# Cross-attention and gated FFN on one core: the scale of the inverse softmax sum moved from VectorE to GpSimd

### What is the reference?

```python
def _L0_xattn_ref(hidden_states, cross_attention_states, attention_mask, ...):
    q = (hidden_states @ q_proj_w.T)...          # 32 heads of 128
    k = (cross_attention_states @ k_proj_w.T)... # 8 heads, each serves 4 query heads
    v = (cross_attention_states @ v_proj_w.T)...
    q = rmsnorm(q, q_norm_w)
    k = rmsnorm(k, k_norm_w)
    scores = jnp.einsum('bhqd,bhkd->bhqk', q, k) * scale + attention_mask
    attn = jax.nn.softmax(scores.astype(jnp.float32), axis=-1).astype(q.dtype)
    out = jnp.einsum('bhqk,bhkd->bhqd', attn, v)
    return out @ o_proj_w.T
...
x = x + _L0_xattn_ref(_layernorm(x), ctx_4096, mask, ...)
x = x + _L0_ffn_ref(_layernorm(x), ...)   # dense layer, zeroed where no cluster is hit
```

### Which lines change?

VectorE no longer multiplies the sum by 1/P_SCALE before the reciprocal. GpSimd multiplies the inverse by P_SCALE, 128 values, and after that, behind a wait on itself, multiplies the exponentials by it. VectorE's low part reads the inverse after GpSimd's high part has been signalled, as before.

```diff
             def inverse(i, h):
-                scaled = held(dve, i + 1)
                 dve.wait_ge(exp_ready, i + 1)
-                nc.vector.tensor_scalar(total[:, h:h + 1], total[:, h:h + 1], 1.0 / P_SCALE, None,
-                                        ALU.mult).then_inc(total_scaled, 1)
-                dve.wait_ge(total_scaled, scaled)
                 nc.vector.reciprocal(inv_total[:, h:h + 1], total[:, h:h + 1]).then_inc(inv_ready, 1)
...
                 pool.wait_ge(inv_ready, summed)
+                nc.gpsimd.tensor_scalar(inv_total[:, h:h + 1], inv_total[:, h:h + 1], P_SCALE, 1.0,
+                                        ALU.mult, ALU.mult).then_inc(inv_scaled, 1)
+                pool.wait_ge(consts_ready, 2)
+                pool.wait_ge(inv_scaled, summed)
                 nc.gpsimd.tensor_scalar(probs[:, h, HI], ring[:, h], inv_total[:, h:h + 1], 1.0,
                                         ALU.mult, ALU.mult).then_inc(p_hi, 1)
```

More of the change, by code:

```diff
@@ L193, in build @@
         scores_done, max_ready, exp_ready = sem("scores_done"), sem("max_ready"), sem("exp_ready")
-        total_scaled, inv_ready, p_hi, p_lo = sem("total_scaled"), sem("inv_ready"), sem("p_hi"), sem("p_lo")
+        inv_scaled, inv_ready, p_hi, p_lo = sem("inv_scaled"), sem("inv_ready"), sem("p_hi"), sem("p_lo")
         pT_landed = [[sem(f"pT_landed{b}_{h}") for h in range(R)] for b in range(2)]
```

### What does the profiler show before the change?

How to read it: one execution, slowest core, us unless ns; L and a number is a source line. 1 busy time by engine, 2 the same in 40 slices (tenths; PEclk the granted TensorE clock), 3 DMA queues, 4 the chain that set the end, 5 groups by cost and what they waited for, 6 DMA issues and landing times.

```text
span 521.0 us, 8810 instructions
## 1 busy us (share of the span) xinstructions
PE 470.3 (90%) x2245; PEld 216.3 (42%) x2245; DVE 419.4 (80%) x970; ACT 264.0 (51%) x562; POOL 251.3 (48%) x326
## 2 busy tenths in 40 slices
PE   4899999987899899989989998999999899966994
PEld 1355555543344344434434443443444344422451
DVE  5966664557788888888899888988888898898677
ACT  1344453355646654764575376458646654863210
POOL 6733332236453773566376446736553773555210
PEclk9999999988999999999999999999999999998898
DMA  8771020005566669576767757585666448545302
GB/s 273 290 249 75 0 81 0 2 1 117 125 138 127 137 111 179 102 159 113 148 118 142 163 101 152 110 161 116 146 142 120 81 90 171 102 81 101 66 17 82
DMA packets 148164, 61.07 MB, mean 117 GB/s; under 512 B 136816, under 2 KB 136944, under 8 KB 147504
## 3 DMA queue, kind: packets, MB, share of 16 engines
q1 hardware_dynamic: 148144, 60.84, 52.8%
HBM read 26.22 MB, written 1.05 MB: 52 GB/s over the span
## 4 chain that ended last, share of the span: by engine, by line
PE 46%; DVE 20%; POOL 14%; issue 14%; ACT 3%; POOLq 1%; DMA 1%; DVEq 1%; ACTq 0%; SPq 0%
PE o_proj L432 10%; POOL w_parts L1110 9%; PE scores L399 7%; DVE stage L918 6%; PE scores L297 6%; PE q_proj L386 6%; PE o_proj L297 4%; POOL stage L1165 4%; PE pv L297 3%; PE pv L415 3%; DVE ring L913 3%; DVE w_parts L746 2%; DVE acc L929 2%; PE q_turn L303 2%; PE q_proj L297 1%
## 5 line engine op out<-in xcount | busy, mean ns | idle before, releaser
L1165 POOL TENSOR_SCALAR stage<-ring,inv_total 128x512 f16<-128x512 f32 x128 | 88.5, 692 | 172.6 <-DVE inv_total L906 172.6
L652 ACT ACTIVATE ring<-ring,neg_max 128x512 f32<-128x512 f32 x128 | 92.3, 721 | 154.7 <-DVE neg_max L913 154.1
L918 DVE SCALAR_TENSOR_TENSOR stage<-ring,inv_total,stage 128x512 f16<-128x512 f32 x128 | 122.3, 956 | 4.2 <-POOL stage L1165 3.8
L913 DVE CUSTOM_DVE_ANT_0 ring<-scores,mask 128x512 f32<-128x512 f32 x128 | 88.0, 687 | 35.8 <-PE scores L399 33.1
L399 PE MATMUL scores<-kT,qT 128*128 (+1 forms) x384 | 104.2, 382 | 2.1 <-DVE normed L766 2.1
L432 PE MATMUL o_proj<-w_parts,attnT 128*128 128x512 f16 x384 | 93.3, 390 | 12.6 <-POOL w_parts L1110 6.6
L415 PE MATMUL pv<-ctx_mem,vals 128*128 128x512 f16 x384 | 93.0, 379 | 0.0
L386 PE MATMUL q_proj<-w_parts,xT 128*128 128x512 f16 x348 | 83.6, 382 | 10.3 <-POOL w_parts L1110 10.2
L1110 POOL TENSOR_TENSOR w_parts<-stage,w_parts 128x512 f16<-128x512 f32 (+1 forms) x68 | 85.4, 1266 | 0.6 <-issue 0.5
L432 PEld LDWEIGHTS o_proj<-w_parts,attnT 128*128 128x128 f16 x384 | 37.1, 100 | 64.0 <-POOL w_parts L1110 12.7
L415 PEld LDWEIGHTS pv<-ctx_mem,vals 128*128 (+1 forms) x384 | 37.6, 98 | 45.1
(11 more groups left out here) (93 smaller groups left out, 501.5 us busy)
## 6 DMA issues: line engine op xcount, KB each, us to landing
stage<-in_wo SPq DMA_DIRECT2D x28, 256.0 KB, 3.7
stage<-in_wq SPq DMA_DIRECT2D x24, 256.0 KB, 3.3
stage<-in_wk SPq DMA_DIRECT2D x8, 256.0 KB, 5.9
stage<-in_wq SPq DMA_DIRECT2D x2, 1024.0 KB, 8.5
ctx_mem<-stage SPq DMA_TRANSPOSE x128, 3.1
stage<-in_wv SPq DMA_DIRECT2D x4, 256.0 KB, 6.1
ring<-in_wv SPq DMA_DIRECT2D x4, 256.0 KB, 7.0
acc<-in_x SPq DMA_DIRECT2D x1, 1024.0 KB, 10.2
```

The source lines that it names most:

```text
L652: nc.scalar.activation(ring[:, h], ring[:, h], ACT.Exp, bias=neg_max[:, h:h + 1], scale=-1.0, accum_out=total[:, h:h + 1]).then_inc(exp_re ...
L913: nc.vector.tensor_tensor_reduce(ring[:, h], S[h][:], mask[:, tt % QB], 1.0 / S_SCALE, BIG, ALU.add, ALU.min, neg_max[:, h:h + 1]).then_in ...
L918: nc.vector.scalar_tensor_tensor(probs[:, h, LO], ring[:, h], inv_total[:, h:h + 1], probs[:, h, HI], ALU.mult, ALU.subtract).then_inc(p_l ...
L1165: nc.gpsimd.tensor_scalar(probs[:, h, HI], ring[:, h], inv_total[:, h:h + 1], 1.0, ALU.mult, ALU.mult).then_inc(p_hi, 1)
```

### How long did it take before?

| | |
|---|---|
| time, median of 3 (lowest to highest) | 521.21 us (518.89 to 521.45) |
| profiled execution: time, span | 522.81 us, 521.0 us |
| TensorE matmul busy | 470.3 us (90%) |
| VectorE busy | 419.4 us (80%) |
| ScalarE busy | 264.0 us (51%) |
| GpSimd busy | 251.3 us (48%) |
| GpSimd's multiplication by the inverse (L1165) | 128 times, 692 ns each |
| GpSimd's low parts of weights (L1110) | 68 times, 1266 ns each |
| chain that ended last | PE 46%, DVE 20%, POOL 14%, issue 14% |

### What was predicted before the run?

TensorE bounds the attention stage, waiting on GpSimd's low parts of the projection weights. Per group 5 x 0.28 us added minus 5 x 0.18 us saved gives +0.5 us, over eight groups +4 us: 525 us, range 519 to 530.

### Did it help?

Run time went up by 3.1%.

The changed kernel took 537.34 us (533.38 to 539.68) against 521.14 us before: a ratio of 1.031 with a 95% interval of [1.024, 1.039], 16.2 us slower. The profiled execution took 539.03 us with a span of 537.2 us; over the span the granted clock of TensorE was 0.972 of full speed, against 0.984 before. The prediction was 525 us with a range of 519 to 530: the direction came true, the size did not.

The account below looks back on a forecast made before the run.

Parts of the forecast that it names:

- the direction: Whole kernel: slower by over 0.5% with a chance of 0.52, within 0.5% with 0.34, faster by over 0.5% with 0.14.
- the reason given: Attention stage: where GpSimd is the limit, the path from exponential's sum to probabilities grows by the whole 0.28 us per head.
- VectorE's gain: Five scalings ahead of GpSimd's low-part stretches return 0.18 us each per group; about 23 us in all, mostly where nobody waits.
- What TensorE waits for: Before q_proj and o_proj, TensorE waits 10.2 and 6.6 us for GpSimd's low parts; a loss would show as longer waits.
- The size of the new step: GpSimd's small operation with a dependent one behind it: 0.28 us per head, estimated from the epsilon addition and power.
- The count of places: One group's chain: five multiplications by GpSimd, three straight behind or ahead of low parts, each taking the new step.
- +0.5: Net per group of heads: 5 x 0.28 - 5 x 0.18 = +0.5 us, over eight groups +4 us.
- The way to "not slower": If the new operation falls into GpSimd's idle time, 5 x 0.18 x 8 = 7 us come back: 514 us.

### Why the direction was right and the size wrong

The main cause: TensorE's two projections wait until GpSimd has made the low parts of their next weights (the second fp16 piece of each fp32 weight). GpSimd makes them between its multiplications for the heads, in two stretches of every group of 16 heads (four tiles of four). The change puts a small operation of GpSimd, and a wait of GpSimd for its result, into six places on the way to the end of these stretches. With the change at those six of 16 heads alone the kernel took 540.6 us, with the change at the other ten alone 520.5 us, against 521 us before. Each group took 1.6 us longer, and in three of the six middle groups TensorE's clock fell besides, 1.7 us each. The direction was right for the reason given. The size was wrong because the cost of the step was set too low, VectorE's gain too high, and the fall of the clock was left out.

- **What TensorE waits for: right.** The prediction said that a slower GpSimd would show as TensorE's longer wait for the low parts. That wait went from 16.8 to 27.9 us, and it stayed at 16.8 us with the change at the other ten heads. That TensorE has no wait charged to VectorE holds only for the six middle groups: in the first and the last group before the change, 15.0 us of waits of TensorE's matmuls were (4.9 and 4.1 us at transposes, 6.0 us at o_proj).
- **The size of the new step: too small.** It was set at 0.28 us, after an addition of 128x4 and the power that waits for it. It measured 0.36 us from the start of the small multiplication to that of the big one, 0.17 of them idle while GpSimd waited for its own result. With VectorE's scaling gone and the small operation writing a tile that nobody reads, so without that wait, it was 0.17 us, and the kernel took 521.8 us in place of 537.3. The Trainium skill, page "GPSIMD Engine Reference", section "Instruction dispatch", says that consecutive instructions of GpSimd are no barrier between its cores, and that a wait on the first one's semaphore belongs between them where the second reads partitions that a different core wrote. The changed kernel has such a wait, and these traces show its price, 0.36 against 0.17 us from start to start; no run here shows whether this kernel needs it.
- **The count of places: five, and it was six.** Five was right for the chain before the change, though four of the five, and not three, stand straight behind or ahead of low parts. The sixth is the first multiplication ahead of the low parts of o_proj. The chain before went through VectorE's low part of the probabilities there; after the change it goes through GpSimd. With the small operation added on GpSimd and VectorE's scaling kept, a group took 2.1 us longer, 6 x 0.36, where 5 x 0.28 = 1.4 us had been forecast.
- **VectorE's gain: too large.** Five scalings of 0.18 us, 0.9 us per group, were to come back. With the scaling taken away and nothing added on GpSimd a group got only 0.5 us shorter. The starts of GpSimd's multiplications show 0.95 us gained and 0.46 us lost again: GpSimd came earlier, met VectorE's low part of the probabilities, and its own first low part took 1.62 us in place of 1.16. This meeting of the two engines was not in the sum. The net per group was so +2.1 - 0.5 = +1.6 us and not +0.5; over the seven groups after the first, about 11 us.
- **TensorE's clock: not in the sum at all.** Behind waits of 2.64 us around the parts of q_proj TensorE fell to 1.2 GHz, for some 3 us in three of six groups, 1.7 us each; before the change these waits were 0.74 + 0.97 = 1.71 us in such a group, and none of the six fell. With five more matmuls in that wait no group of the six fell, and the loss was 10.5 us in place of 16.2, measured on another chip. The Trainium skill, page "TensorE: Matmul & The Clock Gate", Part 1, states that "the default state is throttled, and activity releases the throttle"; the trace agrees, with a granted clock of 0.58 in the 3 us behind the wait and 1.00 again after it. The other three groups had the same waits and no fall, and what decides between them stays open. The four runs of the changed kernel took from 533.4 us, at a mean clock of 0.984, to 539.7 us, at 0.972; so the number of falls seems to differ from run to run, though only one run has a trace.
- **The way to "not slower": half there, and its number was luck.** It was said that the kernel would take 514 us if the new operation fell into GpSimd's idle time. Without any new operation it took 515.0 us. But the forecast gain was 0.9 us in each group, and the six middle groups gave 0.5 us; most of the rest of the gain came in the first group, 2.7 us, and behind the start of the last, 1.8 us, for reasons that no run shows. Nor could idle time take up the step at the six places. In front of three of them GpSimd is not idle. In front of the other three it is idle for 0.81 to 1.83 us, but only until VectorE's inverse arrives, and the step comes after that.

### What carries over to other kernels?

A small operation moved to an engine that is idle half the time is not free. Look at which places of the engine's program order the way to a wait of the bottleneck passes, and count the step there in full, with its wait for its own result; idle time ahead of such a place does not help where the engine is waiting for its input. Count also the places that the way will pass once the engine is slower. Here ten of 16 places took the step at no cost and six cost the whole 16 us. In this kernel longer pauses of TensorE were followed by a lower clock in some groups, 1.7 us each, which a sum of waits leaves out.

### What did the runs show of the hardware?

- VectorE's and GpSimd's operations with two tensors from SBUF held each other up, and the one that started second took longer. VectorE's low part of the probabilities took 0.74 us alone and 1.64 us when GpSimd's low part of a weight had started just before; GpSimd's took 1.16 us when VectorE's was about to end and 1.62 us when VectorE's had started shortly before. This was read from the timelines and not tried by itself. The Trainium skill, page "SBUF — State Buffer", section "Who interferes with whom", states that a VectorE instruction with two SBUF inputs contends with a GpSimd instruction that reads SBUF; these rows agree.
- VectorE's busy time fell by 9.1 us only (419.4 to 410.3), though 128 scalings of 0.145 us, 18.6 us, were gone: its low parts of the probabilities grew from 122.3 to 130.6 us.
- With five matmuls whose result nobody uses, put into a wait of TensorE, the changed kernel lost its three falls of the clock in the six middle groups, and on another chip it took 1.019 times the time of the kernel before in place of 1.031.
